# A Perceiver layer on one core: the experts worked off tile by tile, and the three parts ahead of the MLP added by TensorE

## The chip, the cores and the metric

The kernel runs on one core of a Trainium2 chip. The metric is the device time of one launch in microseconds (us). Times on the trace's axis count from the first instruction of the profiled execution.

## What is computed

One Perceiver layer in fp32: 256 latent rows of 512 channels attend over a context of 25088 rows, then pass through a gated convolution and state space block with an MLP, then through a mixture of 16 small attention experts. Cut to what matters:

```python
q, k, v = heads(ln(x) @ wq.T + bq), heads(ctx @ wk.T + bk), heads(ctx @ wv.T + bv)   # 16 heads of 32
x1 = x + softmax(q @ k.T / sqrt(32)) @ v @ wo.T + bo
z, y = ln(x1), rmsnorm(ln(x1)) * norm_w
s = z + conv3(y) + conv_b + scan(h = tanh(a) * h + b * y)          # along the 256 rows
m = rmsnorm(s) * mlp_w
x2 = x1 + s + (silu(m @ w_gate + b_gate) * (m @ w_up + b_up)) @ w_down + b_down
n = ln(x2)
logits = unit(n) @ unit(sim) - sigmoid(gates)
weights = softmax(relu(logits)) over the positive experts, or over the two best where none is positive
q, k, v = (sum over e of weights[e] * (n @ proj[e]) for proj in (q_proj, k_proj, v_proj))   # 64 wide
out = x2 + sum over e of weights[e] * (causal_attention(q, k, v) @ o_proj[e])
```

The context is 25088 x 512, so almost all the work is in the first two lines.

## The kernel before, in words

Five engines run programs of their own, written out by hand, with semaphores between them. SP issues all DMAs in order. All products that need accuracy are split: an operand x is rounded to fp32r (the high part, a copy on ScalarE: `hi_part`, L1084), the rest x - high is the low part (a subtraction, on VectorE: `lo_part`, L1337), and three products high*high, high*low and low*high are added in PSUM. `up_lo` at L523 is the one such subtraction on POOL.

**Opening** (to the first score). x is normed and turned, the queries are made (L596) and biased (L1217), and the first block of 512 context rows gives four key groups and four value tiles. `STEPS` lists their order with the sample scores `S` (L621) that fix a maximum per row. `start_bank` gives a product one of two PSUM banks in turn, so the third waits until the first has been copied out (`key_hi`, `key_lo`, L1227). The maxima go to DRAM and back into `q_stack` through SP (L402, L404).

**Loop.** 49 blocks; for each 16 slots of 4 heads by 128 keys: scores (L635), exponentials on ScalarE (L997), sums of exponentials into `acc` on VectorE (L1242) and weighted values (L647); the next block's keys and values (L605, L608) are made between them. Two slots of scores are in PSUM at a time, so the scores of slot s wait for the exponentials of slot s - 2.

**Last block** (`attend_block` with `last`). No next block is left to make. TensorE takes two slots of scores, two of weighted values, and so on; products with `pick` (L682) add up the denominators.

**Between the loop and the MLP.** Reciprocals, the output projection (L754: for each group of channels both row tiles), x1, moments (`moments`, L1359), then y (`y0`) and z from x1, both turned by TensorE (L797, L804). ScalarE copies turned y out of PSUM (`yT`, L1103), scales it into `drive` (L1107) and `conv` (L1109), and copies z (`zT`, L1112). VectorE scans `drive` into `state` (L1381), adds the two side taps onto `conv` (L1385, L1389), adds conv onto state (L1394) and state onto z (`xinT`, L1398). ScalarE makes the high part of the MLP's input from that (`zz_hi`, L1117), VectorE the low part.

**MLP.** 16 steps of 128 hidden channels: 24 products for gate and up (L855), on VectorE the scaling (L1420), on ScalarE silu (L1124), on VectorE the product (L1424), on ScalarE its high part (L1129), on VectorE its low part (L1429), and two steps later six products with w_down (L833). PSUM holds two steps of gate and up. Weights of later chunks are split between the steps.

**Experts.** x2, its moments, z3 turned (L871), high and low part. Six projections (q, k, v, each for row tile 0 and 1) of 24 products (L923) into PSUM; `PROJ_BANK` gives the bank. VectorE ranks the 16 logits by comparing each with each (L1486 to L1491), makes weights, weighs each projection (L1513) and adds its experts up (L1518), and between these subtracts the low parts of the v and output weights (`expert_lo(2, i)`, `oproj_lo_part`). The queries and keys of both tiles are turned together when all four are there (L888), then scores (L895), the mask on POOL (L562), exponentials, and one chain for both tiles to `mixed` (L1531), its turning (L944) and the output products (L955).

## Time and profile before

| | us |
|---|---|
| three runs, median (lowest to highest) | 2044.21 (2042.70 to 2044.54) |
| the profiled execution: its time | 2044.40 |
| its span, first to last instruction | 2042.70 |
| TensorE busy / VectorE / ScalarE / POOL in it | 1993.7 / 1472.2 / 1073.5 / 18.8 |
| mean granted clock of TensorE | 0.992 |

A line of the timeline merges neighbouring instructions of one kind: start, the time from the first's start to the last's end, engine, line, operation, tiles, number. The chain that ended last is followed back from the end of the span, so that only what set the end is in it. In the windows view a granted clock of 1.00 is 2.4 GHz and 0.50 is 1.2 GHz. A plain fp32 product is two records, an fp32r product or a transpose is one.

### The profile page before, as it was taken

What the parts mean: (1) busy time and instruction counts of PE and PEld (TensorE: products, weight loads), DVE (VectorE), ACT (ScalarE), POOL (GpSimd) and SP (SyncE); (2) the same over time, 40 slices, a digit from 0 to 9 for tenths busy, and PEclk for the clock granted to TensorE, in tenths of its full rate; (3) what the DMA queues carried; (4) which work ended last, traced back from release to release, by engine and by line L of the source; (5) the groups of instructions that cost most, each with busy time, mean ns of one, the idle gap of its engine ahead of it and who ended that gap; (6) DMA issues with size and microseconds to landing.
All of it is one profiled execution on the core that took longest, in us unless ns stands there. A gap on an engine that the chain in (4) does not pass through costs nothing.

```text
span 2042.7 us, 40597 instructions
## 1 busy us (share of the span) xinstructions
PE 1993.7 (98%) x15073; PEld 1585.6 (78%) x15073; DVE 1472.2 (72%) x1572; ACT 1073.5 (53%) x1279; POOL 18.8 (1%) x23
## 2 busy tenths in 40 slices
PE   8999999999999999999999999999999999996987
PEld 6877787778777877787778777877877787774876
DVE  5777777777777777777777777777777777767676
ACT  3555555555555555555555555555555555546451
POOL 1000000000000000000000000000000000001000
PEclk9999999999999999999999999999999999998999
DMA  6444445445444454454444544544445445438220
GB/s 205 123 114 118 100 112 133 101 102 125 113 116 100 113 133 99 100 130 113 112 103 113 130 99 101 132 113 110 106 113 127 100 102 134 111 73 293 83 83 11
DMA packets 112807, 234.79 MB, mean 115 GB/s; under 512 B 20129, under 2 KB 21889, under 8 KB 106497
## 3 DMA queue, kind: packets, MB, share of 16 engines
q1 hardware_dynamic: 112770, 234.32, 46.1%
q8 instruction: 21, 0.34, 0.1%
q14 instruction: 16, 0.13, 0.0%
HBM read 77.95 MB, written 0.54 MB: 38 GB/s over the span
## 4 chain that ended last, share of the span: by engine, by line
PE 92%; DVE 5%; ACT 2%; DMA 1%; issue 1%; SPq 0%; DVEq 0%; ACTq 0%
PE ps L605 26%; PE ps L608 26%; PE ps L635 19%; PE ps L647 17%; DMA arena<-in_wv 1%; PE ps L923 1%; PE ps L955 1%; DVE wgate_r L1337 1%; DVE wdown L1518 0%; DVE wdown_r L1337 0%; DVE wup_r L1337 0%; DVE x_sb L1420 0%; ACT x_sb L1124 0%; DVE arena L1424 0%; DMA wgate<-in_wgate 0%
## 5 line engine op out<-in xcount | busy, mean ns | idle before, releaser
L1242 DVE TENSOR_TENSOR arena<-arena 128x1024 f32<-128x1024 f32 x392 | 480.3, 1225 | 387.8 <-ACT arena L997 367.0
L997 ACT ACTIVATE arena<-ps 128x1024 f32<-128x1024 f32 x392 | 380.9, 1024 | 468.8 <-PE ps L635 388.0
L1242 DVE TENSOR_TENSOR arena<-arena,probs_high 128x1024 f32<-128x1024 f32 x388 | 475.1, 1225 | 56.6 <-ACT probs_high L997 32.1
L635 PEld LDWEIGHTS ps<-q_stack,k_stack 97*128 97x128 f32 x3136 | 421.2, 190 | 67.1 <-issue 40.3
L635 PE MATMUL ps<-q_stack,k_stack 97*128 97x256 f32 x3136 | 449.9, 286 | 1.6 <-ACT arena L997 0.8
L997 ACT ACTIVATE probs_high<-ps 128x1024 f32<-128x1024 f32 x392 | 380.0, 1025 | 115.9 <-DVE arena L1242 79.0
L608 PE MATMUL ps<-ctx_high,w_split 128*128 128x512 f32 x1568 | 394.0, 393 | 2.6 <-DVE k_split L1227 2.6
L605 PE MATMUL ps<-w_split,ctx_high 128*128 128x512 f32 x1568 | 392.8, 392 | 0.0
L608 PEld LDWEIGHTS ps<-ctx_high,w_split 128*128 128x128 f32 x1568 | 282.6, 189 | 53.7 <-DVE k_split L1227 3.0
L605 PEld LDWEIGHTS ps<-w_split,ctx_high 128*128 128x128 f32 x1568 | 281.7, 189 | 50.6
L1004 ACT ACTIVATE k_split<-ps,small 128x512 fp32r<-128x512 f32 x196 | 135.0, 689 | 244.2 <-PE ps L608 244.2
L608 PE MATMUL ps<-staging_r,w_split 128*128 128x512 f32 x784 | 210.1, 390 | 0.0
L605 PE MATMUL ps<-w_split,staging_r 128*128 128x512 f32 x784 | 209.6, 389 | 0.0
L647 PE MATMUL ps<-arena 128*32 128x256 f32 x3136 | 189.9, 382 | 0.0
L647 PE MATMUL ps<-probs_high,arena 128*32 128x256 f32 x3136 | 188.0, 379 | 0.0
L1227 DVE SCALAR_TENSOR_TENSOR k_split<-ps,small,k_split 128x512 fp32r<-128x512 f32 x196 | 146.9, 750 | 46.4 <-ACT k_split L1004 46.4
L608 PEld LDWEIGHTS ps<-staging_r,w_split 128*128 128x128 f32 x784 | 147.7, 188 | 30.8
L605 PEld LDWEIGHTS ps<-w_split,staging_r 128*128 128x128 f32 x784 | 147.1, 188 | 30.6
L647 PEld LDWEIGHTS ps<-arena 128*32 128x32 f32 x3136 | 91.7, 109 | 84.5 <-issue 33.8
L647 PEld LDWEIGHTS ps<-probs_high,arena 128*32 128x32 f32 x3136 | 101.6, 110 | 67.2
L1234 DVE TENSOR_TENSOR arena<-ps,rows 128x512 f32<-128x512 f32 x196 | 134.0, 684 | 5.6 <-PE ps L605 5.6
L1269 DVE TENSOR_TENSOR staging_r<-staging,ctx_high 128x512 fp32r<-128x512 f32 x188 | 128.1, 681 | 0.0
(222 smaller groups left out, 736.7 us busy)
## 6 DMA issues: line engine op xcount, KB each, us to landing
k_stack<-k_split SPq DMA_DIRECT2D x1176, 128.0 KB, 2.5
staging<-in_ctx SPq DMA_DIRECT2D x49, 1024.0 KB, 5.5
wup<-in_wup SPq DMA_DIRECT2D x2, 2048.0 KB, 12.6
wup<-in_wproj SPq DMA_DIRECT2D x2, 2048.0 KB, 10.8
wgate<-in_wgate SPq DMA_DIRECT2D x1, 3072.0 KB, 15.9
wdown<-in_wdown SPq DMA_DIRECT2D x1, 3072.0 KB, 24.3
wgate<-in_wproj SPq DMA_DIRECT2D x1, 2048.0 KB, 8.9
oproj<-in_oproj SPq DMA_DIRECT2D x1, 2048.0 KB, 13.5
```

The source lines that it names most:

```text
L605: mm = pe.matmul(ps[:, bank, :], context(b, s)[:, c, n * P:(n + 1) * P], w_sb[:, 2 + w, c, :], start=(i == 0), stop=(i == len(terms) - 1))
L608: mm = pe.matmul(ps[:, bank, :], w_sb[:, w, c, n * P:(n + 1) * P], context(b, s)[:, c, :], start=(i == 0), stop=(i == len(terms) - 1))
L635: mm = pe.matmul(ps[:, 2 * (s % 2) + j // 2, (j % 2) * T:(j % 2 + 1) * T], stk[0:STACK, HG * g + j, kt * P:(kt + 1) * P], q_stk[0:STACK, H ...
L647: mm = pe.matmul(ps[j * DH:(j + 1) * DH, 4 + g // 2, (g % 2) * T:(g % 2 + 1) * T], v_sb[:, b[1], kt, (HG * g + j) * DH:(HG * g + j + 1) * DH],
L923: mm = pe.matmul(ps[:, PROJ_BANK[i] + half, :], z_part[:, c, t * P:(t + 1) * P], w_part[:, c, :], start=(n == 0 and c == 0), stop=(n == 2 ...
L955: mm = pe.matmul(ps[:, 2 + t, :], m[:, e, t * P:(t + 1) * P], w[:, e, :], start=(i == 0 and e == 0), stop=(i == 2 and e == ET - 1))
L997: act.activation(probs(s), ps[:, 2 * (s % 2):2 * (s % 2) + 2, :], ACT.Exp, scale=SCALE).then_inc(exp_done, 1)
L1004: act.activation(k_sb[:, 0, g, :], ps[:, bank, :], ACT.Identity, bias=par("b_k")[:, g:g + 1]).then_inc(kh_done, 1)
L1227: v.scalar_tensor_tensor(k_sb[:, 1, g, :], ps[:, bank, :], par("b_k")[:, g:g + 1], k_sb[:, 0, g, :].bitcast(F32), ALU.add, ALU.subtract).t ...
L1234: v.tensor_tensor(v_sb[:, b[1], kt, :], ps[:, bank, :], rows[:, 0, :], ALU.add).then_inc(v_done, 1)
L1242: v.tensor_tensor(acc[:, HG * g:HG * (g + 1), :], acc[:, HG * g:HG * (g + 1), :], probs(s), ALU.add).then_inc(summed, 1)
L1269: v.tensor_tensor(context(b, 1)[:, c], staging[:, b[1], c], context(b, 0)[:, c].bitcast(F32), ALU.subtract).then_inc(ctx_lo_done, 1)
```

## The change

Opening and last block:

```diff
+START_BANKS = [7, 6, 3, 7, 6, 7, 6, 7]
-    return 7 - PRODUCTS.index((kind, n)) % 2
+    return START_BANKS[PRODUCTS.index((kind, n))]
...
+            def idle_products(n, bank):
+
+                for _ in range(n):
+                    pe.matmul(ps[:, bank, 0:P], ones[:, :], ones[:, :], start=True, stop=True)
...
+            pe.wait_ge(ones_set, 1)
+            idle_products(18, 7)
             pe.wait_ge(pad_set, 1)
             open_sums(q_pad)
+            idle_products(5, 7)
...
+                        elif n == 2:
+                            pe.wait_ge(q_biased, 1)
...
+                        for g in range(G):
+                            for s in range(KT * g + 2, KT * g + 6):
                                 if s < SLOTS:
                                     scores(r, b, s)
+                            if g > 0:
+                                pe.wait_ge(summed, r.sums(b) + KT * g)
+                                sum_denominators(g - 1, g == 1)
+                            for s in range(KT * g, KT * (g + 1)):
                                 weighted_sum(r, b, s)
```

VectorE adds two more slots into `acc` (all but the last two), so that six groups of denominator products are left of eight. ScalarE loads the table of exponentials before the loop with an exponential of one column. TensorE's order in the last block, before:

```order
L647 MATMUL ps<-probs_high,arena 32x256 x16
L635 MATMUL ps<-q_stack,k_stack 128x256 x16
L647 MATMUL ps<-arena 32x256 x8
L682 MATMUL ps<-arena,pick 32x256 x4
L635 MATMUL ps<-q_stack,k_stack 128x256 x8
L647 MATMUL ps<-arena 32x256 x8
```

and of the change (scores are L666, weighted values L678, denominators L716 there):

```order
L678 MATMUL ps<-probs_high,arena 32x256 x16
L666 MATMUL ps<-q_stack,k_stack 128x256 x24
L678 MATMUL ps<-arena 32x256 x16
L666 MATMUL ps<-q_stack,k_stack 128x256 x16
L716 MATMUL ps<-arena,pick 32x256 x4
L678 MATMUL ps<-probs_high,arena 32x256 x16
```

Scores (4 to a slot) come in runs of four slots, and the weighted values of four slots behind them.

`idle_products` writes into a bank that nobody reads at the time. The third product now goes to bank 3, and its wait is for the bias on the queries.

Between the loop and the MLP (L754's products first, now tile 0 through all groups and then tile 1, with x1 and its moments per tile):

```diff
-                for g in range(G):
-                    pe.wait_ge(attn_normed, G * r.before + g + 1)
-                    for t in range(QT):
...
+                for t in range(QT):
+                    if r is first_run and t == 1:
+                        pe.wait_ge(flag_ready, 1)
+                    for g in range(G):
...
+            idle_products(20, 5)
...
+            for c in range(CT):
+                for t in range(QT):
+                    pe.matmul(ps[:, c, t * P:(t + 1) * P], z[:, t, c * P:(c + 1) * P], ident[:, :], start=(t == 0), stop=False,
+            idle_products(6, 5)
+            for c in range(CT):
+                pe.wait_ge(y_scaled, CT + c + 1)
+                pe.matmul(ps[:, c, 0:T], ident[:, :], conv[:, c, :], start=False, stop=False, skip_group_check=True)
+            idle_products(4, 5)
+            for c in range(CT):
+                pe.wait_ge(right_added, c + 1)
+                pe.matmul(ps[:, c, 0:T], ident[:, :], state[:, c, :], start=False, stop=True, skip_group_check=True
```

The side taps are added onto `state` right behind the scan; `zz_hi` is made from PSUM; the copy `xinT`, its squares and `zz_lo` come behind it; `gate_lo(0)` moves behind the taps. ScalarE before:

```order
L1084 ACTIVATE gate_hi<-wgate 128x2048
L1098 ACT_TABLE_LOAD
L1098 ACTIVATE scales<-scales 128x4
L1103 ACTIVATE staging<-ps 128x1024
L1107 ACTIVATE early<-staging,taps 128x256 x4
L1109 ACTIVATE early<-staging,small,taps 128x256 x4
```

and of the change:

```order
L1174 ACT_TABLE_LOAD
L1174 ACTIVATE scales<-scales 128x4
L1154 ACTIVATE gate_hi<-wgate 128x2048
L1181 ACTIVATE early<-ps,taps 128x256 x4
L1183 ACTIVATE staging<-ps 128x1024
L1186 ACTIVATE early<-staging,small,taps 128x256 x4
```

The root of the variances and its table load stand ahead of the split of the gate weights, and `drive` is read from PSUM ahead of the copy `yT`.

MLP and experts:

```diff
+                if f >= 1:
+                    h_low(f - 1)
                 v.wait_ge(gate_done, f + 1)
...
+            idle_products(12, 5)
             for t in range(QT):
+                pe.wait_ge(z3_ready, t + 1)
...
+                if t == 0:
+                    idle_products(4, 5)
...
+ORDER = [(0, 0), (1, 0), (2, 0), (0, 1), (1, 1), (2, 1)]
...
+            for half in range(2):
+                pool.wait_ge(hi_done["wv_e"], half + 1)
+                pool.tensor_tensor(chunk(wproj_lo[2], half), chunk(wproj[2], half), chunk(wproj_hi[2], half).bitcast(F32),
+                                   ALU.subtract).then_inc(lo_done["wv_e"], 1)
+            pool.wait_ge(hi_done["oproj"], 1)
+            for half in range(2):
+                part = slice(half * ET // 2, (half + 1) * ET // 2)
+                pool.tensor_tensor(oproj_lo[:, part, :], oproj[:, part, :], oproj_hi[:, part, :].bitcast(F32),
+                                   ALU.subtract).then_inc(lo_done["oproj"], 1)
```

`h_low` is the low part of a step's hidden channels, now between the next step's scaling and product. The last piece is POOL's program, and the subtractions in it were VectorE's. The additions to x1 move from ahead of steps 2 and 4 to behind steps 3 and 7. The gate products with the low weights come fourth of six. The ranking of the logits becomes two rounds of maximum and mask on 32 elements instead of five instructions on 512. The mask of the scores is added in PSUM by a product with `causal`; queries, scores, exponentials, `mixed` and the output products run per tile, those of tile 0 between the projections of tile 1. TensorE's order around the last projection and behind it, before:

```order
L888 MATMUL ps<-ident,wdown 64x128 x4
L923 MATMUL ps<-wgate_r,arena_r 128x512 x4
L923 MATMUL ps<-wup_r,arena_r 128x512 x4
L923 MATMUL ps<-wgate_r,arena_r 128x512 x4
L895 MATMUL ps<-wdown 128x256 x2
L923 MATMUL ps<-wgate_r,arena_r 128x512 x4
L923 MATMUL ps<-wup_r,arena_r 128x512 x4
L923 MATMUL ps<-wgate_r,arena_r 128x512 x4
L931 MATMUL ps<-ident,wdown 128x128 x4
L938 MATMUL ps<-wdown 128x64 x4
L944 MATMUL ps<-ident,wdown 128x128 x16
L955 MATMUL ps<-staging_r,wdown_r 128x512 x8
```

and of the change (projections are L1001, turned `mixed` L966, scores L938, output products L1024 there):

```order
L957 MATMUL ps<-wdown 128x64
L1001 MATMUL ps<-wgate_r,arena_r 128x512 x4
L1001 MATMUL ps<-wup_r,arena_r 128x512 x4
L930 MATMUL ps<-ident,wdown 64x128 x2
L966 MATMUL ps<-ident,wdown 128x128 x8
L1001 MATMUL ps<-wgate_r,arena_r 128x512 x4
L938 MATMUL ps<-wdown 128x256
L940 MATMUL ps<-causal,ident 128x128
L1024 MATMUL ps<-staging_r,wdown_r 128x512 x8
L1024 MATMUL ps<-gate_hi,wdown_r 128x512 x8
L947 MATMUL ps<-ident,wdown 128x128 x2
L1024 MATMUL ps<-staging_r,arena_r 128x512 x8
```

Tile 0's attention and `mixed` are turned inside the last projection, and tile 1's scores and exponentials stand inside the output products of tile 0.

## Rows read from the trace of the kernel before

**Rows 1.** the windows view by stage: window, length, each engine's busy us (instructions), clock, DMA
```profile
0.00:51.13 51.13, 41.57 (x179) 34.15 (x180) 26.75 (x37) 18.45 (x25) 8.37 (x18) 0.97 0.66 205
51.13:1836.72 1785.59, 1785.59 (x13825) 1415.77 (x13825) 1303.89 (x1347) 966.33 (x1149) 0.00 (x0) 1.00 0.47 112
1836.72:1858.77 22.05, 21.16 (x260) 13.75 (x256) 14.70 (x13) 17.23 (x18) 0.71 (x1) 1.00 0.83 273
1858.77:1876.95 18.18, 10.98 (x60) 6.05 (x61) 10.18 (x22) 6.22 (x5) 9.07 (x4) 0.87 0.75 281
1876.95:1887.69 10.74, 1.70 (x9) 1.30 (x8) 10.58 (x24) 9.16 (x16) 0.00 (x0) 0.66 0.97 373
1887.69:1967.05 79.36, 75.05 (x496) 68.16 (x496) 53.59 (x68) 37.45 (x50) 0.00 (x0) 0.97 0.20 74
1967.05:2042.70 75.65, 57.65 (x253) 46.45 (x252) 52.52 (x67) 18.69 (x19) 0.62 (x1) 0.91 0.11 42
```

**Rows 2.** the timeline, opening: start, us, engine, line; in brackets idle before, releaser
```profile
28.27 3.11 PE L608 MATMUL ps<-ctx_high,w_split 128*128 128x512 f32 x8 [2.60 <-DVE k_split L1227]
...
34.07 7.64 SPq L394 DMA_DIRECT2D k_stack<-k_split  x12
...
46.62 0.28 SPq L404 DMA_DIRECT2D q_stack<-max_dram  x1
```

**Rows 3.** the chain that ended last, opening, third key product: start, us, what
```profile
28.27 4.61 PE ps L608 x12
```

**Rows 4.** the chain, experts: half a projection's twelve products
```profile
2010.85 2.77 PE ps L923 x12
```

**Rows 5.** the timeline, last block of the loop, ScalarE's first four exponentials
```profile
1837.49 3.80 ACT L997 ACTIVATE arena<-ps 128x1024 f32<-128x1024 f32 x4 [3.57 <-PE ps L635]
```

**Rows 6.** the chain, last block: denominators, two slots of scores, two of weighted sums
```profile
1841.23 0.43 PE ps L682 x8
1841.66 1.14 PE ps L635 x8
1842.80 1.00 PE ps L647 x16
```

**Rows 7.** the timeline between loop and MLP, output projection first
```profile
1862.45 7.13 PE L754 MATMUL ps<-staging,early 128*128 128x512 f32 x16
...
1870.42 1.43 DVE L1359 BATCH_NORM_STATS2 stats<-early 128x6 f32<-128x512 f32 x2
...
1872.62 1.28 ACT L1098 ACT_TABLE_LOAD   x1
...
1874.97 1.97 PE L797 MATMUL ps<-ident,early 128*128 128x128 f32 x8 [5.38 <-DVE early L1374]
...
1878.03 1.70 ACT L1107 ACTIVATE early<-staging,taps 128x256 f32<-128x256 f32 x4
...
1881.00 1.64 DVE L1385 SCALAR_TENSOR_TENSOR early<-staging,taps,early 128x255 f32<-128x255 f32 x4
...
1892.88 1.89 PE L812 MATMUL ps<-early,ones 128*128 128x256 f32 x8
```

**Rows 8.** the timeline, TensorE, the eight logit products (two records each)
```profile
1981.99 1.85 PE L880 MATMUL ps<-simn,wdown 128*128 128x16 f32 x16
```

**Rows 9.** the windows view, TensorE alone, MLP: first step and a later one
```profile
1887.69:1892.76 5.07, 5.07 (x23) 0.50 0.05 15
1941.22:1945.48 4.26, 4.26 (x31) 1.00 0.00 0
```

**Rows 10.** the groups by line and form, from 1967.05 to the end, VectorE
```profile
L1518 DVE TENSOR_REDUCE wdown<-wdown 128x64 f32<-128x1024 f32 x6 | 11.6, 1940 | 0.2
...
L1513 DVE TENSOR_TENSOR wdown<-ps,route 128x1024 f32<-128x1024 f32 x6 | 7.3, 1220 | 0.7 <-PE ps L923 0.7
...
L1337 DVE TENSOR_TENSOR wup_r<-wup,wgate_r 128x2048 fp32r<-128x2048 f32 x2 | 4.6, 2280 | 0.0
```

**Rows 11.** the groups by line, POOL, its only arithmetic on large tiles
```profile
L523 POOL TENSOR_TENSOR wup_r<-wup,arena_r 128x2048 fp32r<-128x2048 f32 x2 | 9.0, 4525 | 1827.6 <-ACT arena_r L1043 1827.6
```

More of the change, by code:

```diff
@@ L62 @@
 PAIRS = SLOTS // 2
-ADDED = SLOTS * NB - KT
+ADDED = SLOTS * NB - 2
 DENS = 7
@@ L71, with left_by @@
 PRODUCTS = [step for step in STEPS if step[0] in "KV"]
+START_BANKS = [7, 6, 3, 7, 6, 7, 6, 7]
 def start_bank(kind, n):
-    return 7 - PRODUCTS.index((kind, n)) % 2
+    return START_BANKS[PRODUCTS.index((kind, n))]
+def left_by(kind, n):
+    i = PRODUCTS.index((kind, n))
+    same = [m for m in range(i) if START_BANKS[m] == START_BANKS[i]]
+    return PRODUCTS[same[-1]] if same else None
 SMALL = {}
@@ L460, in _ @@
                 move(again)
+                sp.wait_ge(projected, 2 * QT)
             for rest, (a, z) in enumerate(((0, 1), (1, CHUNKS))):
@@ L1272, in sum_block @@
                 def sum_block(b, first, last, load):
-                    for s in range(SLOTS - KT if last else SLOTS):
+                    for s in range(SLOTS - 2 if last else SLOTS):
                         sum_exps(r, b, s, first)
@@ L1350, in expert_lo @@
                         chunk(wproj_hi[w], half), half + 1)
-            def oproj_lo_part(half):
-                part = slice(half * ET // 2, (half + 1) * ET // 2)
-                lo_part("oproj", oproj_lo[:, part, :], oproj[:, part, :], oproj_hi[:, part, :], 1)
-            def moments(src):
-                for t in range(QT):
-                    chained(v.bn_stats(stats[:, t, :], src[:, t, :]))
-                for t in range(QT):
-                    chained(v.bn_aggr(mv[:, t, :], stats[:, t, :]))
             for t in range(QT):
@@ L1486, in _ @@
[L1486 to L1492 removed]
+            chained(v.tensor_scalar(fewcol[:, 2, :], fewcol[:, 0, :], 0.0, None, ALU.is_le))
@@ L1535, in _, with weigh @@
-            for t in range(QT):
-                v.wait_ge(mix_hi_done, t + 1)
-                v.tensor_tensor(mix_lo[:, :, t * P:(t + 1) * P], ps[:, (0, 6)[t]:(0, 6)[t] + 2, :].rearrange(
-                    "p b (e q) -> p (b e) q", q=P), mix_hi[:, :, t * P:(t + 1) * P].bitcast(F32), ALU.subtract
-                    ).then_inc(mix_lo_done, 1)
+            HE = EXPERTS // 2
+            def weigh(i, t, experts):
+                n = experts.stop - experts.start
+                bank = PROJ_BANK[i] + experts.start // HE
+                return v.tensor_tensor(weighted[:, i % 2, experts.start * EH:experts.stop * EH].rearrange(
+                    "p (e d) -> p e d", e=n), ps[:, bank:bank + n // HE, :].rearrange("p b (e d) -> p (b e) d", d=EH),
+                    in_weights[:, t, experts].rearrange("p (e o) -> p e o", o=1).to_broadcast([P, n, EH]), ALU.mult)
@@ new lines, in out_weights, with mix @@
+            def out_weights(t):
+                v.wait_ge(pr_ready, t + 1)
+                chained(v.reciprocal(fewcol[:, 7, t:t + 1], fewcol[:, 5, t:t + 1]))
+                chained(v.tensor_scalar(route[:, 4, t, :], weights[:, t, :], fewcol[:, 7, t:t + 1], None, ALU.mult))
+            def mix(t):
+                v.wait_ge(attended, t + 1)
+                at = 2 * P * (1 - t)
+                for half in range(2):
+                    experts = slice(half * HE, (half + 1) * HE)
+                    v.tensor_tensor(mixed[:, t, half * HE * EH:(half + 1) * HE * EH].rearrange("p (e d) -> p e d", e=HE),
+                                    ps[:, 4 + t, at:at + EH].rearrange("p (o d) -> p o d", o=1).to_broadcast([P, HE, EH]),
+                                    route[:, 4, t, experts].rearrange("p (e o) -> p e o", o=1).to_broadcast([P, HE, EH]),
+                                    ALU.mult).then_inc(mixed_ready, 1)
@@ new lines, in mix_low @@
+            def mix_low(t):
+                for half in range(2):
+                    part = slice(half * ET // 2, (half + 1) * ET // 2)
+                    v.wait_ge(mix_hi_done, 2 * t + half + 1)
+                    ins = v.tensor_tensor(mix_lo[:, part, t * P:(t + 1) * P], ps[:, MIX_BANK[t] + half, :].rearrange(
+                        "p (e q) -> p e q", q=P), mix_hi[:, part, t * P:(t + 1) * P].bitcast(F32), ALU.subtract)
+                ins.then_inc(mix_lo_done, 1)
+            for i, (w, t) in enumerate(ORDER[:5]):
+                v.wait_ge(proj_made, i + 1)
+                weigh(i, t, slice(0, EXPERTS)).then_inc(proj_used, 1)
+                v.wait_ge(proj_used, i + 1)
+                add_up(qkv[:, w, t, :], i, slice(0, EXPERTS)).then_inc(qkv_ready, 1)
+                if i == 3:
+                    row_maximum(0)
```

491 lines of the change are left out of this document (251 added, 240 removed).

## The prediction, made before the changed kernel ran

> **What bounds the kernel now.** I read the windows view first, cut at the ends of the stages [rows 1]. The loop over the context takes 1785.59 of the 2042.70 us, and TensorE is busy for all of it at clock 1.00. The change leaves the loop's body alone, so it is worth nothing there. In the 257.1 us around it TensorE is busy for 208.1 and idle for 49.0: 9.6 in the opening, 0.9 in the last block, 7.2 and 9.0 between loop and MLP, 4.3 in the MLP, 18.0 from there to the end; and the clock is 0.66 to 0.97 in the stages with idle time. So the second question in each stage is what TensorE waits for, from the chain and the timeline, and the third is how slowly it runs behind such a wait. Stage after stage depends on the one before, so what a stage saves reaches the end in full.
>
> **Opening.** The third key product waits 2.60 us for the first one's bank to be emptied [rows 2], and then its twelve products take 4.61 us [rows 3] where twelve of 512 columns take 2.77 at full clock [rows 4], since the clock fell in the wait. With a bank of its own it follows at once: 2.60 + 1.84 = 4.4 us, and the first score moves from 51.13 to 46.7. What is late next is SP: it issues key copies until 34.07 + 7.64 = 41.71 whatever TensorE does, and only then sends the maxima out and back [rows 2]. Before, the read-back was issued at 46.62 and had landed by 51.13 at the latest; now 5.0 us are left for both ways. Bounds 0 and 4.4; I take 4.4, as 16 KB are little. The 18 and 5 idle products lie ahead of work that waits for the loads anyway: nothing. The early table of exponentials: nothing, TensorE did not wait for the first exponential. **-4.4.**
>
> **Last block.** An exponential takes 3.80 / 4 = 0.95 us [rows 5], two slots of scores 1.14, two of weighted values 1.00, one group of denominators 0.43 [rows 6]. Before, two and two alternate, 2.14 us against 1.90 on ScalarE: TensorE is the bound. In runs of four, slots three and four must each wait for an exponential: the third starts 0.77 + 0.95 after the first (0.77 is from the stage's start at 1836.72 [rows 1] to the first exponential at 1837.49), the fourth 0.95 later and takes 0.57, so a run lasts 3.3 instead of 2.3, with just under 2.0 of weighted values and 0.43 behind it 5.65 a group against 4.28 and the same 0.43. Two full groups lose some 1 us each; two denominator groups less give 0.9 back, and VectorE's two more sums end in time. I walk it to 23.2 against 22.05: **+1.2** (0 to +2.5).
>
> **Loop to turned y** (18.18). Tile 0's moments now run while tile 1 is projected: one addition and one of the two halves of 1.43 [rows 7], -1.1. The table load of 1.28 stood behind the gate split and in front of the root; now it is done early, -1.3. The eight transposes took 1.97 at half clock; at full clock 1.0 less. Against this the 20 idle products: a plain fp32 product is two records, 0.116 each with 16 columns [rows 8], 0.236 with 256 [rows 7], so 0.23 to 0.47 a product; with 128 columns nearer the first, 0.24. That is 4.8 us behind the projection. There y was ready 5.4 us after it (1862.45 + 7.13 to 1874.97 [rows 7]), and is now after 5.4 - 1.1 - 1.3 = 3.0: +1.8. **-1.6** (+3 with the dear end).
>
> **To the first gate product** (10.74). From turned y: four scalings 1.70 and the copy of y, about 1.0, meanwhile the scans; then left taps 1.64 and right taps 1.66 [rows 7] end 6.2 us on. conv joins beside them in PSUM. The four idle products end there too; then four products with `state`, 256 columns, two records of 0.22 each, 1.75, and the last high part 0.43: 8.5. The two rounds of additions are gone. **-2.2.**
>
> **MLP** (79.36). The first step ran at clock 0.50 for 5.07 us [rows 9]; 2.9 at full clock. It now stops about 0.8 for the low part of its input, which comes later. Steps 0 and 1, the sums of squares 1.75 and the turning 1.0 make 9.2. Then 14 steps of 4.26 (a later step, clock 1.00 and no idle time [rows 9]), two down steps of 1.4, and the first down step still waits 1.3 for VectorE's split: 63.7. That TensorE is the bound needs VectorE under 4.26: before, a step with a weight split was scaling, wait, product, wait, low part and 2.28 [rows 10], 4.8 in all; now the low part fills silu's wait, 4.0 in all. 72.9: **-6.5** (-4 if VectorE stays late).
>
> **To the end** (75.65). TensorE's work: twelve halves of 2.77 [rows 4] are 33.2, 48 output products at that pace 11.1, logits 1.85, small turns and scores 3. Ahead of it 16 idle products and eight transposes 4.8; VectorE's two tiles take less. Behind it tile 1's last mixing, 2.0, and the last addition with its store, 3.2. Together 59.2, if nothing else waits. The bank of a fourth projection must be free at 23, and VectorE has used it at 19. VectorE weighs and adds a projection in 1.22 + 1.94 = 3.2 [rows 10] against 5.5 on TensorE and, rid of four splits of 2.28, ends tile 0 in time; its ranking is as long as before or a little shorter. The exponential of the weights now stands behind the output weights' split on ScalarE and comes some 18 us into the stage, as VectorE gets there. POOL needs 4.53 for a half [rows 11]: from 10 us on, where ScalarE has the first high half of the v weights, its four end at about 14.5, 19, 23.5 and 28; TensorE wants the second at 21 and the fourth at 44. So POOL is hidden with 2 us to spare. **-16.4.** What no row shows is how POOL and VectorE get on with each other: both of POOL's subtractions lie where VectorE reads PSUM and one SBUF operand. Bounds 0 and the second rival's 13; I take 0, the row that there is.
>
> The Trainium skill speaks against that value: its page "SBUF — State Buffer", section "Who interferes with whom", says that a VectorE instruction with two SBUF inputs and a GpSimd instruction that reads SBUF use one read port, and that the later one is held until the other has finished. No run here shows it. By that rule the stage gives -3 and the sum is the second rival's.
>
> **Sum.** -4.4 + 1.2 - 1.6 - 2.2 - 6.5 - 16.4 = -29.9 us. The profiled execution took 2044.4 (span 2042.7 and 1.7 around it), the median of the runs is 2044.2, so the two hardly differ: **2014.5 us.** A measurement can tell 0.2% from no change, 4.1 us, so faster means under 2040.1.
>
> **Rivals.**
> 1. The forecast: 2014.5, its own range 2010 to 2020. For it: six terms, and TensorE's bare work allows each. Chance 0.45.
> 2. POOL holds VectorE. The ranking is 26 small instructions, more than half with two SBUF operands, due 12 us into the last stage, when POOL runs its four halves back to back until 28. If each must wait for the half that is running, VectorE gets through only when POOL is done, and the weights are ready at 33 instead of 18. TensorE's fourth projection then waits for a bank until 34.5 instead of 22.8, and turning the first queries adds one: +13, and 0 to 3 for the clock that falls in a gap of 12. 2027 to 2031. Against it: nothing in the trace. Chance 0.39.
> 3. The idle products don't hold the clock: 1.0 at y, 2.2 in the first MLP step and 2 to 3 in the experts come back: 2020. For it: the rows show falls behind gaps of 2.6 us, and TensorE still waits in places. Chance 0.07.
> 4. The opening does not do what it says, because the maxima hold the first score at 51: 2019. Chance 0.06.
> 5. Slower than before: POOL's halves, with VectorE and ScalarE busy around them, take p instead of 4.53. The fourth is due 34 us behind the first's start, so the end moves by 4p - 34; from p = 16.0 on it eats the whole 29.9. Against it: 3.5 times the row. Chance 0.03.
>
> **How the numbers follow.** The range takes the first case from its own low end, without the loss in the last block and with idle products at 0.23, to the second with its clock loss: 2010 to 2031; some 0.15 lies outside, mostly above. Faster 0.96 (cases 1 to 4, and a little of the last), same 0.02, slower 0.02.
>
> **What would show it.** The first score at about 46.7; the denominators 23.2 after the last block begins; the first gate product 25 us after that; the MLP in 73 with TensorE busy for 71 of it; from there 59 to the end, with the third and fourth projections back to back. Rival 2 shows as a wait of about 12 us of TensorE before the fourth projection, with VectorE's small instructions several us apart, one behind each of POOL's. Rival 3 shows as clock 0.50 behind the idle products, rival 4 as a wait of TensorE for the maxima, rival 5 as long rows on POOL. The prediction is wrong at its root if the loop's 1785.6 us change, and wrong in a term where a stage differs from its sum by over 1 us.

## The result and the profile after

The change is worth far less than forecast. The changed kernel takes 2040.31 us, median of 20 runs (2036.6 to 2041.31), against 2044.47 for the kernel before on the same chips (20 runs); the ratio is 0.9975, 95% interval 0.9969 to 0.9981. That is 4.2 us faster where 29.9 were forecast. The profiled execution has a span of 2038.9, so what follows accounts for 3.8 us.

The windows view of the changed kernel, cut where [rows 1] cut the kernel before (window, length, each engine's busy us with instructions for TensorE, its weight loads, VectorE, ScalarE and POOL, granted clock, DMA share, GB/s):

```profile
0.00:48.11 48.11, 43.95 (x226) 37.80 (x226) 26.85 (x39) 19.74 (x27) 8.37 (x18) 1.00 0.68 207
48.11:1833.68 1785.57, 1785.57 (x13824) 1416.63 (x13824) 1304.05 (x1345) 964.45 (x1148) 0.00 (x0) 1.00 0.48 112
1833.68:1857.17 23.49, 20.61 (x244) 13.61 (x240) 17.16 (x14) 16.98 (x17) 0.27 (x1) 1.00 0.87 285
1857.17:1881.91 24.74, 17.63 (x100) 12.61 (x101) 9.61 (x21) 6.11 (x5) 9.68 (x20) 0.86 0.74 282
1881.91:1890.47 8.56, 7.92 (x53) 6.54 (x52) 7.78 (x13) 6.38 (x14) 0.00 (x0) 1.00 0.49 181
1890.47:1963.69 73.22, 71.59 (x497) 66.52 (x498) 54.95 (x70) 40.64 (x52) 0.00 (x0) 1.00 0.20 72
1963.69:2038.90 75.21, 58.41 (x286) 47.55 (x284) 58.71 (x78) 18.70 (x24) 19.45 (x4) 0.90 0.14 50
```

Read its second column against [rows 1] and the terms of the sum:

| stage | before | forecast | after | missed by |
|---|---|---|---|---|
| to the first score | 51.13 | 46.7 | 48.11 | +1.4 |
| loop | 1785.59 | 1785.59 | 1785.57 | 0 |
| last block | 22.05 | 23.2 | 23.49 | +0.3 |
| to the turned y | 18.18 | 16.6 | 24.74 | **+8.2** |
| to the first gate product | 10.74 | 8.5 | 8.56 | 0 |
| MLP | 79.36 | 72.9 | 73.22 | +0.3 |
| to the end | 75.65 | 59.2 | 75.21 | **+16.0** |

Two stages hold 24 of the 26 us. The last stage is as long as before although TensorE's work in it (58.41) is about what it was. The timeline of that stage, VectorE's ranking, POOL and TensorE's fourth projection (start, us, engine, line; in brackets idle before and its releaser), shows why:

```profile
1972.81 2.29 DVE L1420 TENSOR_TENSOR wup_r<-wup,arena_r 128x2048 fp32r<-128x2048 f32 x1
1973.68 10.48 POOL L578 TENSOR_TENSOR wup_r<-wup,wgate_r 128x2048 fp32r<-128x2048 f32 x2 [106.69 <-ACT wgate_r L1154]
1975.49 0.19 DVE L1543 TENSOR_TENSOR route<-ps,scales 128x32 f32<-128x32 f32 x1 [0.39 <-PE ps L922]
1975.72 3.94 DVE L1544 TENSOR_TENSOR route<-route,siggate 128x32 f32<-128x32 f32 x1
1979.69 4.51 DVE L1546 TENSOR_SCALAR route<-route 128x32 f32<-128x32 f32 x1
1984.12 9.01 POOL L583 TENSOR_TENSOR gate_hi<-oproj,staging_r 128x2048 fp32r<-128x2048 f32 x2
1984.24 0.19 DVE L1547 TENSOR_REDUCE fewcol<-route 128x2 f32<-128x32 f32 x1
1984.46 4.24 DVE L1548 TENSOR_SCALAR fewcol<-fewcol 128x2 f32<-128x2 f32 x1
1988.73 4.44 DVE L1549 TENSOR_TENSOR route<-route,fewcol 128x32 f32<-128x32 f32 x1
...
1999.13 2.05 PE L1001 MATMUL ps<-arena_r 128*128 128x512 f32 x4 [12.64 <-DVE wdown L1581]
```

Four of VectorE's instructions on 32 or 2 elements a partition take 3.9 to 4.5 us each, and each ends as one of POOL's halves ends (POOL's two rows hold two halves each; the first lasts 5.93 us, the others 4.5 to 4.6). The last ends at 1993.17, POOL at 1993.13; the rest of the ranking then runs at 0.2 us an instruction. TensorE waits 12.64 us for the bank, and its next eight products take 2.05 and 1.91 for four where 1.07 is full pace: the clock fell in the wait. This is the second rival, wait and place as it said.

The other stage, on the timeline between the output projection and the turned y:

```profile
1869.64 1.72 PE L593 MATMUL ps<-ones 128*128 128x128 f32 x13 [1.65 <-issue]
...
1870.50 1.00 DVE L1447 TENSOR_SCALAR early<-early,mv,scales 128x512 f32<-128x512 f32 x2
...
1875.01 5.92 PE L593 MATMUL ps<-ones 128*128 128x128 f32 x27 [3.64 <-issue]
1880.72 1.19 PE L829 MATMUL ps<-ident,early 128*128 128x128 f32 x8
```

VectorE has y at 1871.50, 3.5 us behind the projection (forecast: 3.0). TensorE turns it at 1880.72, 9.2 us later, since the 20 idle products (40 records) stand in its queue first, and they don't run through: 1.65 us of nothing ahead of them, then 13, then 3.64 us of nothing that the trace can name ("issue"), then 27, at half clock behind that gap (0.22 a record where the first 13 took 0.13). In the kernel before the same stretch was one wait of 5.38 put down to VectorE [rows 7].

In the opening the third key product now starts at once, as forecast; the sampled scores behind it meet a new wait of 0.90 that the forecast had no room for:

```profile
25.07 2.00 PE L637 MATMUL ps<-ctx_high,w_split 128*128 128x512 f32 x8
...
28.89 1.11 PE L652 MATMUL ps<-k_split,early_r 128*128 128x128 f32 x8 [0.90 <-ACT k_split L1073]
...
48.11 1.19 PE L666 MATMUL ps<-q_stack,k_stack 97*128 97x256 f32 x8 [1.13 <-DVE arena L1317]
```

### The profile page after: what moved, and what is told of

Same layout as the page of the kernel before. It is cut to its first block, busy times and chain, and to the rows that moved or that the text cites. A ratio compares the mean times of both kernels' runs of the same rounds, so it can differ in the third digit from the quotient of the medians.

```text
span 2038.9 us, 40926 instructions
## 1 busy us (share of the span) xinstructions
PE 2005.7 (98%) x15220; PEld 1601.3 (79%) x15220; DVE 1479.1 (73%) x1578; ACT 1073.0 (53%) x1285; POOL 37.8 (2%) x42
## 4 chain that ended last, share of the span: by engine, by line
PE 95%; DVE 2%; ACT 1%; DMA 1%; issue 1%; SPq 0%; DVEq 0%; ACTq 0%
PE ps L634 26%; PE ps L637 26%; PE ps L666 19%; PE ps L678 17%; PE ps L896 2%; PE ps L1001 1%; PE ps L871 1%; DMA arena<-in_wv 1%; PE ps L593 1%; PE ps L1024 1%; PE ps L786 0%; DVE arena L1325 0%; DVE route L1546 0%; DVE route L1549 0%; DVE fewcol L1548 0%
## 5 line engine op out<-in xcount | busy, mean ns | idle before, releaser
L666 PEld LDWEIGHTS ps<-q_stack,k_stack 97*128 97x128 f32 x3136 | 421.3, 191 | 69.2 <-issue 40.7
L666 PE MATMUL ps<-q_stack,k_stack 97*128 97x256 f32 x3136 | 450.6, 286 | 3.9 <-ACT arena L1066 2.0
L678 PE MATMUL ps<-arena 128*32 128x256 f32 x3136 | 189.5, 382 | 0.0
L678 PE MATMUL ps<-probs_high,arena 128*32 128x256 f32 x3136 | 187.1, 379 | 0.0
L678 PEld LDWEIGHTS ps<-arena 128*32 128x32 f32 x3136 | 92.2, 110 | 84.4 <-issue 33.8
L678 PEld LDWEIGHTS ps<-probs_high,arena 128*32 128x32 f32 x3136 | 102.1, 110 | 67.1 <-ACT probs_high L1066 0.2
```

Source lines behind the costliest of these rows:

```text
L666: mm = pe.matmul(ps[:, 2 * (s % 2) + j // 2, (j % 2) * T:(j % 2 + 1) * T], stk[0:STACK, HG * g + j, kt * P:(kt + 1) * P], q_stk[0:STACK, H ...
L678: mm = pe.matmul(ps[j * DH:(j + 1) * DH, 4 + g // 2, (g % 2) * T:(g % 2 + 1) * T], v_sb[:, b[1], kt, (HG * g + j) * DH:(HG * g + j + 1) * DH],
```

## The experiments

Two theories, one for each stage. **Hold:** POOL's halves and VectorE's ranking cannot run at the same time; rival: the ranking is slow for another reason. **Queue:** the idle products stand in the way of y, and TensorE's program runs out among them; rival: the gap is TensorE's own and lands elsewhere. Then the smaller terms. All twelve edits are to the changed kernel. Times are medians; the gain is the difference to the kernel before on the same chip, less the 4.2 us of the change itself. Stages come from the timelines, cut at the end of TensorE's last product, up to 0.15 from the windows above.

| kernel | us | before | gain on the change | first score | last block | turned y | to gate | MLP | to end |
|---|---|---|---|---|---|---|---|---|---|
| changed | 2040.31 | 2044.47 | | 48.11 | 23.42 | 24.81 | 8.56 | 73.37 | 75.06 |
| e1_no_idle_y | 2034.57 | 2044.61 | 5.9 | 48.04 | 23.41 | 16.14 | 12.35 | 73.38 | 75.62 |
| e2_idle_six | 2037.29 | 2044.61 | 3.2 | 47.98 | 23.42 | 20.08 | 9.97 | 73.37 | 75.00 |
| e3_pool_late | 2032.15 | 2044.61 | 8.3 | 47.79 | 23.42 | 23.46 | 8.56 | 73.38 | 67.82 |
| e4_v_on_vector | 2025.77 | 2044.61 | 14.7 | 47.10 | 23.41 | 25.86 | 8.56 | 73.35 | 60.45 |
| e5_late_loads | 2034.62 | 2045.12 | 6.3 | 47.62 | 23.42 | 19.61 | 8.57 | 73.37 | 74.34 |
| e6_both | 2019.21 | 2045.12 | 21.7 | 46.38 | 24.94 | 16.27 | 12.45 | 73.40 | 60.48 |
| e7_pairs | 2037.03 | 2045.12 | 3.9 | 47.00 | 21.14 | 24.78 | 8.57 | 73.40 | 74.93 |
| e8_no_idle_tail | 2030.53 | 2045.12 | 10.4 | 45.98 | 24.67 | 16.50 | 8.11 | 73.39 | 74.17 |
| e9_all_three | 2014.31 | 2045.39 | 26.9 | 46.87 | 21.12 | 15.96 | 10.06 | 73.37 | 62.46 |
| e10_all_and_loads | 2013.51 | 2045.39 | 27.7 | 47.02 | 21.12 | 15.11 | 7.97 | 73.37 | 60.34 |
| e11_old_banks | 2044.37 | 2045.39 | -3.1 | 51.28 | 23.42 | 24.71 | 8.56 | 73.40 | 74.73 |
| e12_h_low_behind | 2046.68 | 2045.39 | -5.4 | 47.30 | 23.44 | 24.61 | 8.56 | 79.05 | 76.17 |

**POOL behind the ranking.**

```diff
+            pool.wait_ge(proj_used, 1)
             for half in range(2):
                 pool.wait_ge(hi_done["wv_e"], half + 1)
```

> The changed kernel, but POOL's four halves wait until VectorE has weighed the first projection, so that none runs beside the ranking. Theory (POOL's piece holds VectorE's ranking): no ranking instruction is over 0.3 us where four of them were 3.9 to 4.5, the weights are ready 18 us into the last stage instead of 34, and the fourth projection no longer waits 12.6 us; but TensorE now waits for the v weights' low halves, about 5 us ahead of the first and 3 ahead of the second, since they come at 24 and 28.5 us. The last stage takes 66 to 69 us instead of 75.1, the whole gains 6 to 9. If VectorE's weighing (PSUM and one SBUF operand) is held by POOL too, each of those beside POOL's four takes some 4 us instead of 1.2 and the stage stays over 71. Rival (VectorE's small instructions are slow here for another reason): rows of 4 us stay in the ranking, and the stage is longer than 75.

Measured: the last stage 67.82, inside the theory's 66 to 69. Its timeline:

```profile
1974.06 0.19 DVE L1545 TENSOR_TENSOR route<-route,siggate 128x32 f32<-128x32 f32 x1
1974.28 0.18 DVE L1547 TENSOR_SCALAR route<-route 128x32 f32<-128x32 f32 x1
...
1979.99 1.22 DVE L1582 TENSOR_TENSOR wdown<-ps,route 128x1024 f32<-128x1024 f32 x1
...
1981.30 9.04 POOL L579 TENSOR_TENSOR wup_r<-wup,wgate_r 128x2048 fp32r<-128x2048 f32 x2 [114.64 <-DVE wdown L1582]
1983.06 1.22 DVE L1582 TENSOR_TENSOR wdown<-ps,route 128x1024 f32<-128x1024 f32 x1
...
1985.87 2.08 PE L1002 MATMUL ps<-wup_r,arena_r 128*128 128x512 f32 x4 [5.57 <-POOL wup_r L579]
```

The instructions that took 3.94 and 4.51 take 0.19 and 0.18 with POOL idle, and the ranking lasts 6.1 us instead of 22. VectorE's weighing, which reads PSUM and one SBUF operand, takes 1.22 with POOL idle (1979.99) and 1.22 beside it (1983.06): it is not held. POOL's halves are simply late now, and TensorE waits 5.57 for the first; the 3 us expected ahead of the second did not come.

**The v weights on VectorE, POOL behind the ranking with the output weights only.**

```diff
-            for half in range(2):
-                pool.wait_ge(hi_done["wv_e"], half + 1)
...
+            pool.wait_ge(proj_used, 1)
             pool.wait_ge(hi_done["oproj"], 1)
...
             expert_lo(1, 1)
+            expert_lo(2, 0)
+            expert_lo(2, 1)
```

> The changed kernel with the v weights' two low halves on VectorE ahead of the ranking (2.28 us each), and POOL's two halves of the output weights waiting until the first projection is weighed. Theory (POOL's piece holds VectorE's ranking): the ranking ends some 4.6 us later than it could, 23 us into the stage, TensorE's fourth projection waits about 1.5 us instead of 12.6, and the stage takes 60 to 62.5 us instead of 75.1: 12.5 to 15 us in all. Rival (the wait of the fourth projection comes from the length of the ranking and not from POOL): the two halves more on VectorE make it later still, and the kernel is slower than the changed one.

Measured: 60.45, and 14.7 us off the whole. VectorE does 4.49 us more work ahead of the ranking, and TensorE's fourth projection follows the third (its last products start at 1985.42 and take 1.07) without a wait:

```profile
1975.05 4.49 DVE L1417 TENSOR_TENSOR wup_r<-wup,wgate_r 128x2048 fp32r<-128x2048 f32 x2
...
1979.67 0.19 DVE L1543 TENSOR_TENSOR route<-route,siggate 128x32 f32<-128x32 f32 x1
...
1986.45 1.15 PE L998 MATMUL ps<-arena_r 128*128 128x512 f32 x4
```

The rival is out: more work on VectorE made the stage shorter. The forecast's 59.2 for this stage is within 1.3 us of a kernel in which POOL holds nobody.

**No idle products ahead of y, and six.**

```diff
-            idle_products(20, 5)
```

> The changed kernel without the 20 idle products ahead of the turned y. There they ran in two pieces, 13 records from 1869.64 and 27 from 1875.01 to 1880.9, with 3.64 us between them in which TensorE waited for nothing that the trace shows, while VectorE had y ready at 1872.42. Theory (the products stand in the way of y): the eight transposes start 15.3 us after the denominators instead of 23.6, end at 17.3, and run at half clock; 7.5 us come off that stage and 1 to 2.5 are given back at half clock until the MLP's first steps: 5 to 6.5 us in all. Rival (the gap is a wait of TensorE itself and only moves): it lands on the transposes or the sums behind them, and the whole gains under 2.5 us.

```diff
-            idle_products(20, 5)
+            idle_products(6, 5)
```

> The changed kernel with 6 idle products instead of 20 ahead of the turned y. Six are 12 records and 12 weight loads, fewer than the 13 records that ran ahead of the 3.64 us gap. Theory 1 (TensorE ran out of program there, behind the jump over the other path, whatever stands in it): the gap falls behind the first one or two transposes, y is turned 18 to 19.5 us after the denominators, and the whole gains 4 to 5.5 us. Theory 2 (the idle products themselves make the gap): no gap, transposes from 15.3 to 16.5 us after the denominators, and 6 to 7.5 us in all. Rival (it is an idle stretch that lies anywhere in this stage): the gap stays between the six and the first transpose as long as it was.

TensorE's timeline without them (first fence) and with six (second):

```profile
1871.18 1.97 PE L828 MATMUL ps<-ident,early 128*128 128x128 f32 x8 [3.27 <-DVE early L1446]
1872.94 1.27 PE L835 MATMUL ps<-ident,arena 128*128 128x128 f32 x5
1875.31 2.51 PE L835 MATMUL ps<-ident,arena 128*128 128x128 f32 x11 [1.10 <-issue]
```

```profile
1869.62 1.60 PE L593 MATMUL ps<-ones 128*128 128x128 f32 x12 [1.74 <-issue]
1871.08 0.33 PE L829 MATMUL ps<-ident,early 128*128 128x128 f32 x1
1875.41 1.65 PE L829 MATMUL ps<-ident,early 128*128 128x128 f32 x7 [4.00 <-issue]
```

In all three kernels the nameless gap stands behind the thirteenth product: 13 idle ones, 12 idle ones and a transpose, eight transposes and five sums. So it belongs to a place in TensorE's program and not to what stands there, and it ends at about the same time, 1875.0 to 1875.4. Without idle products the wait for y covers most of it (1.10 is left), with six it lands on y itself. The first kernel gained 5.9 of an expected 5 to 6.5; in its profile, 4.4 shorter than the change's, y's stage wins 8.7, and 3.8 come back ahead of the gate and 0.6 at the end. The 3.8 are the gap, half clock and the ten idle products that still stand there, the six of them 2.77 us long; the kernel without any, below, tells them apart. The six gained 3.2 where 4 to 5.5 were expected: place as theory 1 said, gap longer (4.00).

**Are these gaps TensorE's program, queued behind the weights' loads?**

```diff
             for rest, (a, z) in enumerate(((0, 1), (1, CHUNKS))):
                 sp.dma_start(wgate[:, :, a * 512:z * 512], ...
                              ).then_inc(gate_loaded[rest], 16)
+                if rest == 0:
+                    sp.wait_ge(y_turned, 1)
                 sp.dma_start(wdown[:, a * CF:z * CF, :], ...
```

> The changed kernel, where SP sends only the first quarter of the gate weights behind the output projection and waits for the turned y before it sends the down weights and the other gate weights; the 20 idle products stay. Theory (TensorE's program comes through the same transfers as the weights, and the 3.64 us gap is a piece of it that stands behind them): the gap falls under 1.5 us, the transposes start 2 to 4 us earlier than 23.6 us after the denominators, and the whole gains 2 to 4 us if the down weights still come in time. Rival (the fetch is as long without other transfers): the gap stays between 3 and 4 us and the time within 1 us.

```profile
1869.07 1.72 PE L595 MATMUL ps<-ones 128*128 128x128 f32 x13 [1.57 <-issue]
1872.17 3.17 PE L595 MATMUL ps<-ones 128*128 128x128 f32 x27 [1.39 <-issue]
1875.18 1.04 PE L831 MATMUL ps<-ident,early 128*128 128x128 f32 x8
```

The gap behind the thirteenth falls from 3.64 to 1.39; the one ahead of the first stays (1.57), although the DMA engines moved next to nothing then (9 GB/s from 1867 to 1869). So the weights lengthen the second gap, and some 1.5 us are there without them. Behind the short gap the 27 take 3.17 instead of 5.92, since the clock did not fall, and y is turned 5.2 us earlier, more than the 2 to 4 expected, as is the whole gain of 6.3. The MLP, which needs the late weights, stays at 73.37. The trace counts program pieces as transfers of their own on the same DMA engines (queue: packets, MB, share; 1850 to 1895 of the changed kernel):

```profile
q1 hardware_dynamic: 3874, 10.88, 62.5%
q8 instruction: 5, 0.08, 0.7%
```

The same view in short windows shows when each packet of q8 moves. In the changed kernel they are at 1867.08 and 1872.66, and TensorE goes on at 1869.64 and 1875.01, 2.6 and 2.4 us later. Here they are at 1866.58 and 1869.68, and it goes on at 1869.07 and 1872.17, 2.5 us later both times. In all the other profiles too, each nameless gap in this stage ends 2.3 to 2.7 us behind a packet of q8. So the gaps end with a fetch (that q8 carries TensorE's program is inferred from these times); without the weights the second packet comes 3.1 us behind the first instead of 5.6.

The Trainium skill's page "Runtime: NRT & Kernel Launch", section "Instruction fetch mechanics", says that each engine fetches its program by DMA in blocks, ahead of its use, and that a taken branch to a place not yet held makes it wait for a fetch. These runs agree: TensorE jumps over the second path's code here, and both gaps (1.65 and 3.64) stand behind that jump. That the second packet was queued behind the weights is inferred from its earlier time here; no row shows when it was asked for.

**No idle products from y on.**

```diff
-            idle_products(20, 5)
...
-            idle_products(6, 5)
...
-            idle_products(4, 5)
...
-            idle_products(12, 5)
...
-                if t == 0:
-                    idle_products(4, 5)
```

> The changed kernel without any idle products from the turned y on (20, 6, 4, 12 and 4 taken out; those of the opening stay). Beside the kernel that leaves out the 20 alone (2034.6): theory (the others hold the clock): the MLP's first step and what lies ahead of it run at clock 0.50, the MLP takes 2 to 3 us longer and the turned rows of the experts 1 us at half clock, of which 1 us is given back where the 12 hold up the first turn: 2036 to 2039. Rival (they hold nothing that matters): 2032.5 to 2035.

Measured: 2030.53, below both. Most of the 4.5 us that it gains on the kernel without the 20 lie ahead of the gate, 8.11 against 12.35: there TensorE was late itself, and the six and the four (2.77 and 1.05 us) stood in its way. The clock theory fails in the MLP. The windows view, TensorE alone, two stretches of the last block and the MLP's first two steps:

```profile
1835.20:1837.40 2.20, 2.13 (x12) 0.58 0.93 204
1837.40:1840.00 2.60, 2.60 (x34) 0.70 0.42 87
1880.84:1888.20 7.36, 6.91 (x49) 1.00 0.59 218
```

The first steps run at clock 1.00 without any of these products. The half clock of [rows 9] came from the 9.0 us wait ahead of them, which the change removes by other means. In the experts TensorE waits 1.56 and 1.41 for the two tiles without the 12 and 4, the clock fell in this profile (0.53 from 1958.2 to 1961.6), and the first projection's first eight products took 1.91 for four. This kernel can't show what that costs, as POOL still holds the ranking: TensorE waits 11.06 ahead of the fourth projection, and the stage is 0.9 us shorter, not longer (74.17 against 75.06). The last block, untouched here, shows the clock falling in its own waits (0.58 and 0.70): 24.67 instead of 23.42; e6_both has the same.

**Both repairs at once** (the diffs of e1_no_idle_y and e4_v_on_vector together).

> Both repairs in one kernel: no idle products ahead of the turned y, the v weights' low halves on VectorE ahead of the ranking, POOL's two halves of the output weights behind the first weighing. If the two losses are separate, their gains add: 5.7 and 14.5 off the changed kernel's 2040.3, so 2018.5 to 2021.5. Rival (one shift eats part of the other, as the weights of the experts or of the MLP come no earlier): 2022 to 2026.

2019.21: the gains add.

**The last block in pairs.**

```diff
-                        for g in range(G):
-                            for s in range(KT * g + 2, KT * g + 6):
+                        for k in range(PAIRS):
+                            for s in (2 * k + 2, 2 * k + 3):
...
-                            if g > 0:
+                            if k in (3, 5, 7):
...
-                            for s in range(KT * g, KT * (g + 1)):
+                            for s in (2 * k, 2 * k + 1):
```

> The changed kernel with the last block in pairs of slots again, and the changed denominators. Theory (runs of four wait for their exponentials): the waits of 0.64 us at the third slot of each run and 0.18 at the fourth go but for the first pair's, and from the block's first score to the end of the denominators it takes 21.8 to 22.6 us instead of 23.4; the whole gains about 1 us. Rival (the denominators or the last sums decide): 23.2 to 23.6, no gain.

21.14 against 23.42, a little better than expected: the runs of four cost 2.3 us, and the two denominator groups that the change saves are worth 0.8 against the kernel before, 21.98 on this cut [rows 1]. The other 1.6 of its gain is not the edit's: 1.1 is an earlier first score, with the same opening.

**The opening's banks as before.**

```diff
-START_BANKS = [7, 6, 3, 7, 6, 7, 6, 7]
+START_BANKS = [7, 6, 7, 6, 7, 6, 7, 6]
```

> The changed kernel with the banks of the opening as before, the third key product in the first one's bank. Theory (that wait and the clock behind it are the opening's gain): TensorE waits about 2.6 us ahead of the third key product, and the first score starts at 50.5 to 52 instead of 47 to 48: 2.5 to 4.5 us slower than the changed kernel. Rival (the first score is set by something else): within 1 us.

The wait is back, and with it all of the opening's gain:

```profile
28.44 2.51 PE L637 MATMUL ps<-ctx_high,w_split 128*128 128x512 f32 x8 [2.89 <-DVE k_split L1310]
```

**The MLP's low parts behind their own product.**

```diff
-                if f >= 1:
-                    h_low(f - 1)
                 v.wait_ge(gate_done, f + 1)
...
+                h_low(f)
                 if f == 0:
...
-            h_low(FT - 1)
```

> The changed kernel with the low part of each MLP step behind that step's own product on VectorE, as before, instead of one step later in the wait for silu. Theory (VectorE's queue is what the later steps waited for): the MLP takes 75.5 to 78 us instead of 73.4, the waits of 0.2 to 0.8 us ahead of the steps with a weight split are back; the whole 2 to 4.5 slower. Rival (the order of the six products and the idle time ahead of the MLP made the gain): MLP within 1 us of 73.4.

79.05 instead of 73.37, more than expected, and not where it was expected: the waits ahead of the steps are back with 0.34 and 0.20, but 3.08 us stand ahead of the last down products, for the low part at the end of VectorE's queue. VectorE's timeline over one step with a weight split (the split itself, 2.28, left out), with the low part behind the product (first) and as the change has it (second):

```profile
1920.91 0.68 DVE L1486 TENSOR_TENSOR x_sb<-ps,arena 128x512 f32<-128x512 f32 x1
...
1923.14 0.42 DVE L1479 TENSOR_TENSOR arena_r<-arena,arena_r 128x256 fp32r<-128x256 f32 x1 [0.48 <-ACT arena_r L1206]
...
1925.68 0.68 DVE L1486 TENSOR_TENSOR x_sb<-ps,arena 128x512 f32<-128x512 f32 x1
```

```profile
1921.21 0.68 DVE L1486 TENSOR_TENSOR x_sb<-ps,arena 128x512 f32<-128x512 f32 x1
1921.81 0.41 DVE L1479 TENSOR_TENSOR arena_r<-arena,arena_r 128x256 fp32r<-128x256 f32 x1
...
1925.37 0.69 DVE L1486 TENSOR_TENSOR x_sb<-ps,arena 128x512 f32<-128x512 f32 x1 [0.21 <-PE ps L896]
```

Step to step 4.77 us with no idle time ahead of the next, against 4.16 with 0.21 of waiting for TensorE: the 4.8 and 4.0 of the prediction. The first steps ran at clock 1.00 here too, so undoing this move alone costs 5.7 of the MLP's 6.1.

**Three repairs, and with the late loads.** The edits of e8_no_idle_tail, e4_v_on_vector and e7_pairs together, then that of e5_late_loads as well.

> The changed kernel with three repairs: no idle products from the turned y on, the v weights' low halves on VectorE with POOL's two halves behind the first weighing, and the last block in pairs. If the losses are separate, by stages: first score 46 to 48, the loop's 1785.6, last block 21.2, turned y 16.4, to the first gate product 8.1, MLP 73.4, to the end 59.5 to 60.5; 2010 to 2013 for the span, 2011.5 to 2015 for the median, which is below both kernels by 25 us or more. Rival (one repair's gain is another's cover): over 2017.

> The kernel with the three repairs, and SP also waits for the turned y before it sends the down weights and the other gate weights. Theory (these loads hold up TensorE's program): the gap of about 1 us behind the thirteenth product after the jump goes, 0.5 to 1.5 us less than the kernel with three repairs. Rival (without idle products the wait for y covers the fetch, and the later loads cost as much as they give): within 0.5 us of it.

2014.31 (2012.33 to 2017.47, 5 runs) and 2013.51 (2012.43 to 2014.42): ratios to the kernel before 0.9847 (0.9834 to 0.9861) and 0.9846 (0.9833 to 0.9859). Both beat both kernels by about 27 us and more; they are not told apart from each other. In the second the gap behind the thirteenth product is gone, which is the mechanism expected, but 0.8 us of medians do not show a gain. Their profiles are 4.9 us apart (spans of 2015.4 and 2010.5; the first is of an execution near the upper end of its five). 2.9 of it lie from the denominators to the gate, where the gap of 0.99 and more of the half clock lie, and 2.1 in the experts, by the clock of their start, two windows from the last down product on, without idle products in either:

```profile
1952.94:1963.38 10.44, 7.49 (x25) 0.67 0.82 307
```

```profile
1950.16:1957.90 7.74, 4.79 (x24) 1.00 1.02 376
```

The same waits let the clock fall in one and not in the other, 2.7 us apart for the same work. What decides it stays open. With the 12 and 4 in place the stage takes 60.48 in e6_both, without them 60.34 where the clock stays up and 62.46 where it falls: they can save 2.1 us and cost next to nothing. A kernel with the three repairs that keeps them wasn't tried.

## Why the prediction was wrong

The predicted 2014.5 missed by 26, and 2010 to 2031 missed too. By its own steps:

- **"Bounds 0 and the second rival's 13; I take 0, the row that there is."** This step failed, and it is the largest. Beside POOL's rows on large tiles in the trace of before [rows 11], from 1858.06 to 1867.08, VectorE's instructions read PSUM or were a reduction, as these two, so that row could not speak for 0. The second rival had mechanism, place and price: four instructions held, one behind each half, a wait of 12.64 for its 12, and a stage of 75.2 for its 72 to 75. It deserved more than 0.39. With POOL out of the ranking's way the stage is 60.45, so 14.6 of its 16 us were this; the last 1.3 over the forecast stay open. The Trainium skill's rule (page "SBUF — State Buffer", section "Who interferes with whom") decided rightly against the nearest row.

```profile
1860.84 0.42 DVE L1289 TENSOR_REDUCE fewcol<-early 128x1 f32<-128x256 f32 x1
1861.29 0.43 DVE L1293 TENSOR_TENSOR early<-ps,early 128x256 f32<-128x256 f32 x1
```

- **"That is 4.8 us behind the projection", the idle products "+1.8".** This step failed as well. Their durations were priced, their program was not: I took TensorE to run its queue without a break, where two gaps of 1.65 and 3.64, each ended by a fetch of its program, and the half clock behind them made 12.7 us of the 4.8. Even the dear end (+3 for the stage, measured +6.6) did not hold that, and so the range failed: the second rival's 2027 to 2031, with the 8.2 of this stage and the 1.4 of the opening, is 2037 to 2041, which holds what was measured. y itself came nearly when forecast, 3.5 us behind the projection for 3.0.
- **Opening, -4.4:** -3.0. The mechanism was right (undone, the first score is back at 51.28), the size was off: the sampled scores wait 0.90 for ScalarE, a wait that the longer one had covered, and the first score waits 1.13 instead of 0.78. The profile puts that down to VectorE, which is done at 47.70; 0.41 us pass from there to the score, where 0.06 passed before. SP sent its key copies until 44.22 and not 41.71, so the maxima left at 44.27, their read-back was issued at 46.25, and most likely the score waited for it to land. So the fourth rival was right in kind, for some 0.4 us and not 4. With this opening other kernels start the first score at 45.98 to 48.04, so up to 2 us of it are spread.
- **Last block, +1.2:** +1.4, by the waits that were walked. The clock's fall in them, in two of the other profiles, was not foreseen.
- **To the first gate product, -2.2:** -2.2; the taps end 6.2 us behind the turned y, as walked.
- **MLP, -6.5:** -6.1, right in sum and not in parts, so in part by luck. The first step's half clock was put at 2.2 of it; with VectorE's order undone and the first steps at full clock the stage is 79.05, within 0.5 of before. So VectorE's queue was the bound of the later steps, and the clock of the first, it seems, cost nothing behind it; that kernel places the weights' splits a little differently from before, so this is not shown apart.
- The third rival (the clock) did not come where it was named: y was turned in 1.19 us instead of 1.97, the experts' rows in 0.60 for four, and the MLP kept clock 1.00, with idle products and without. The first and fifth did not come either; POOL's halves took 5.93, 4.61 and twice 4.5 us, far from 16.

## What to carry to other kernels

Work that is moved to an idle engine is not free until the two engines' instructions have been seen to run at the same time, form by form; where the trace has no such pair, take the rule's price for the forecast and not zero, or put the moved work where the other engine has none of that form. Idle products to hold the clock belong in a wait that is sure to be longer than they are, and never behind a jump, where the program itself may be late; their queue is in order, so a gap among them delays the real work. A wait in the trace that is put down to another engine can hide a slow fetch, which shows as soon as something is placed in the wait.

## What was not expected of the hardware

- VectorE's TENSOR_SCALAR was held as long as TENSOR_TENSOR with two SBUF operands: 4.51 and 4.24 us, with one SBUF tensor read and 32 or 2 elements. TENSOR_REDUCE from SBUF was not (0.19 at 1984.24, while POOL ran), nor was a TENSOR_TENSOR from PSUM and SBUF (0.19 at 1975.49, 1.22 in e3_pool_late). The Trainium skill's page "SBUF — State Buffer", section "Who interferes with whom", lists `tensor_scalar` among the operations that can take both ports, and says that `tensor_reduce` never contends on trn2; the rows agree. The prediction had counted two-operand instructions alone.
- The hold works both ways: POOL's first pair took 10.48 us instead of 9.01, and its start at 1973.68 falls into a VectorE subtraction that ended at 1975.10, 1.42 us later.
- With one opening and the same code ahead of it, the first score moved by 2.1 us from kernel to kernel (45.98 to 48.11). Why is open.
